# One attention block between two routed feed-forwards on one core: row scalars taken one at a time, the steps of the loop placed anew, and the first four tiles stacked together

## The edit

- GpSimd's scaling takes one scalar of each row and the constant 1.0 where it took two scalars of each row. VectorE forms the product (sum, times inverse, times lambda) itself, in two instructions of one element a row where there was one of two.
- GpSimd's shift of the short item is a product and a sum with a bias, where it was a difference and a product. VectorE forms that bias in a further small instruction for each step.
- Items are split and placed anew on all engines: energies in three parts, weighing in two, projections, output matrix and expert in two halves each, layernorm statistics in separate slots; the short item's energies come first. The lengths of the waits follow (three signals for the energies of a step where there were two).
- The four small products of the rotation become two of twice the width.
- In the prologue tiles 0 to 3 are turned into one buffer (in the place of tiles of the input that have been stored) and stacked together by 24 DMAs; tile 4 has 24 of its own as before.

```diff
-                    gp.tensor_scalar(... ex[j % 4][:, 1, lo:hi], esum[:, j, i, 0:1], gam[:, j, i:i + 1], ALU.mult, ALU.mult)
+                    gp.tensor_scalar(... ex[j % 4][:, 1, lo:hi], gam[:, j, i:i + 1], 1.0, ALU.mult, ALU.mult)
...
-                    gp.tensor_scalar(... df[j % 4][:, lo:hi], dmax[:, j, 0:1], rsum[:, j, 0, 0:1], ALU.subtract, ALU.mult)
+                    gp.tensor_scalar(... df[j % 4][:, lo:hi], rsum[:, j, 0, 0:1], dbias[:, j, 0:1], ALU.mult, ALU.add)
...
-                    dve.tensor_scalar(gam[:, j, :], rsum[:, j, :, 1], lam[:, ds(h, 1)], None, ALU.mult)
+                    for i in range(2):
+                        ins = dve.tensor_scalar(gam[:, j, i:i + 1], esum[:, j, i, 0:1], rsum[:, j, i, 1:2],
+                                                lam[:, ds(h, 1)], ALU.mult, ALU.mult)
...
+            def long_half(j, part):
+                return range(2) if part == 2 else (part ^ (j % 4 == 1),)
+            HALVES = (range(KT // 2), range(KT // 2, KT))
...
+                def stack_four():
+                    turned_out.wait(sp, TB * 3 - 1)
+                    for dst, order, c0, c1, done in ((ks, (0, 0, 1), CQ, NC, stacked_k),
+                                                     (qs, (0, 1, 0), 0, CQ, stacked_q)):
+                        to = dst[:, :, :].rearrange("p (r c i) n -> p r c i n", r=2, i=4)
+                        for j, part in enumerate(order):
+                            for i in range(4):
+                                sp.dma_start(to[j * D:(j + 1) * D, 0, :, i, :],
+                                             four[i * D:(i + 1) * D, part, c0:c1, :]).then_inc(done, 16)
...
                 load_again(0)
                 for g in range(2, NT // 4):
                     sp.wait_ge(x1_st[g], 16)
-                stack_first(0)
-                stack_first(1)
                 load(AHEAD)
-                stack_first(2)
-                stack_first(3)
-                stack_first(4)
+                stack_four()
+                for s in (stacked_q, stacked_k):
+                    sp.wait_ge(s, TB * 192 + 16)
+                stack(TB, None)
...
                 run_bodies(dve,
-                           [[(0, row_bias(1)), (0, row_bias(0))],
-                            [(1, inv_sums), (4, diff_bias), (1, gamma), (3, difference(0))],
-                            [(8, take_head), (3, difference(1))]],
+                           [[(0, row_bias(0)), (0, row_bias(1)), (0, row_bias(2)), (0, row_bias(3)),
+                             (1, inv_sums)],
+                            [(4, diff_bias(0)), (4, diff_bias(1)), (1, gamma)],
+                            [(3, difference(0)), (8, take_head), (3, difference(1))]],
...
                 run_bodies(ac,
-                           [[(7, probs(1)), (0, exps(1))],
-                            [(0, exps(0)), (6, probs(0))],
+                           [[(7, probs(1)), (0, exps(0))],
+                            [(0, exps(1)), (0, exps(2)), (6, probs(0)), (0, exps(3))],
                             [(5, shift)]],
...
                 run_bodies(pe,
-                           [[(0, energies(1)), (0, energies(0))],
-                            [(7, turn_diff(1)), (8, weigh)],
-                            [(6, turn_diff(0))]],
+                           [[(7, turn_diff(0))],
+                            [(0, energies(0)), (0, energies(1)), (8, weigh(0)), (8, weigh(1)),
+                             (0, energies(2)), (7, turn_diff(1))],
+                            []],
```

More of the change, by code:

```diff
@@ L232, in x1_at, with three @@
             return hall[:, at:at + n, :]
-        def three(eng, acc, a_hi, a_lo, b_hi, b_lo, first=True, last=True):
-            for k in range(KT):
+        def three(eng, acc, a_hi, a_lo, b_hi, b_lo, first=True, last=True, ks=range(KT)):
+            for k in ks:
                 eng.matmul(acc, a_hi(k), b_hi(k), start=first and k == 0, stop=False)
@@ L977, in program, with p_turned @@
                        .rearrange("p (a n) -> p a n", a=2))
-            p_turned = (turned[:, :, :, :], ex[3][:, :, :].rearrange("p a n -> p (a n)").bitcast(F16)
-                        .rearrange("p (a c s) -> p a c s", a=2, c=NC))
+            four = x1_at(AHEAD, NC).rearrange("p t e -> p (t e)").bitcast(F16).rearrange("p (a c s) -> p a c s", a=2, c=NC)
+            def p_turned(u):
+                return four[:, :, :, u * P:(u + 1) * P] if u < TB else turned[:, :, :, :]
             p_norms = (norms[:, 0:10], norms[:, 10:20])
@@ L1102, in _ @@
             def _(sp):
-                for s in (stacked_q, stacked_k, x2_st, y2_st):
+                for s in (x2_st, y2_st):
                     sp.sem_inc(s, 16)
+                for s in (stacked_q, stacked_k):
+                    sp.sem_inc(s, (TB - 1) * 192 + 16)
                 def load(u):
@@ L1205, in _, with row_bias @@
                 dve.memset(vs[:, :, :, D:DV], 1.0).then_inc(ones_set, 1)
-                def row_bias(i):
+                def row_bias(n):
                     def f(at):
                         j = at.j
[L1211 to L1215, removed]
+                        i, a = n < 2, n - 2 if n >= 2 else long_half(j, n)[0]
+                        if n < 3:
+                            e_done.wait(dve, at.units(3, n))
+                        part = energy(j, i)[:, a, :]
+                        dve.tensor_scalar(part, part, nesc[:, 0:1], None, ALU.mult, ALU.min,
+                                          accum_out=nbias[:, j, i, a:a + 1]).then_inc(bias_done.sem, 1)
                     return f
@@ L1243, in difference, with diff_bias, f @@
                     return f
[L1245 to L1249, removed]
+                def diff_bias(i):
+                    def f(at):
+                        j = at.j
+                        diff_done.wait(dve, at.units(2, i))
+                        dve.tensor_scalar(dbias[:, j, i:i + 1], dmax[:, j, i:i + 1], rsum[:, j, i, 0:1], -1.0,
+                                          ALU.mult, ALU.mult).then_inc(dbias_done.sem, 1)
+                    return f
                 def take_head(at):
@@ L1318, in prologue @@
                     stats(AHEAD)
+                    aggregate(AHEAD)
+                    variance(AHEAD)
                     normalise(AHEAD)
@@ L1333, in rotate @@
                     for r in range(2):
[L1334 to L1337, removed]
+                        ins = dve.tensor_tensor(
+                            o4[:, :, :, r, :], s4[:, :, :, 1 - r, :],
+                            n4[:, :, r, :].unsqueeze(1).broadcast_to([P, heads, 2, D // 2]), ALU.mult)
                     ins.then_inc(rope_v.sem, 1)
@@ L1646, in _ @@
                 run_bodies(gp,
[L1647 to L1654, removed]
+                           [[(5, shift), (2, mask)],
+                            [],
+                            [(2, scale(0)), (2, scale(1))]],
+                           {2: [square], 4: [post(head_root), post(low_heads), prep(rope_add(0))],
+                            5: [prep(rope_low(0))], 11: [prep(rope_add(1))], 13: [post(root2)],
+                            14: [prep(rope_low(1)), post(low2)], 17: [prep(rope_add(2))],
+                            18: [prep(rope_low(2))]},
+                           {20: [root], 23: [low]},
                            prologue,
@@ L1663, in _, with exps @@
                 ac.wait_ge(ones_set, 1)
-                def exps(i):
+                def exps(n):
                     def f(at):
                         j = at.j
+                        i, a = n < 2, n - 2 if n >= 2 else long_half(j, n)[0]
                         lo, hi = span(j, i)
[L1669 to L1673, removed]
+                        bias_done.wait(ac, at.units(4, n if n < 2 else 3))
+                        ac.activation(ex[j % 4][:, a, lo:hi], energy(j, i)[:, a, :], ACT.Exp,
+                                      bias=nbias[:, j, i, a:a + 1], scale=-1.0,
+                                      accum_out=esum[:, j, i, a:a + 1]).then_inc(exp_done.sem, 1)
                     return f
@@ L1788, in first_chunks @@
                     c0, c1 = CHUNKS[n]
+                    if u == 0 and n == 0:
+                        for g in range(AHEAD // 4, (AHEAD + NC - 1) // 4 + 1):
+                            ac.wait_ge(x1_st[g], 16)
                     rt_done.wait(ac, 3 * u + n)
-                    if u >= 2:
-                        ac.wait_ge(stacked_k if c0 >= CQ else stacked_q, (u - 1) * 192 + 16)
-                    ac.copy(p_turned[u % 2][:, :, c0:c1, :],
+                    ac.copy(p_turned(u)[:, :, c0:c1, :],
                             p_pair(P_C[n])[:, :, 0:(c1 - c0) * P].rearrange("p a (c s) -> p a c s", s=P))\
@@ L1907, in _, with energies @@
                     s.start(pe)
-                def energies(i):
+                def energies(part):
                     def f(at):
                         j = at.j
-                        if j == 0 and i == 1:
```

(58 more changed lines are left out.)

82 lines of the change are left out of this document (48 added, 34 removed).

## The computation

```python
x = x + 0.5 * ffn(layernorm(x))     # router, top-k tokens of 16 experts, one shared matrix
x = x + attention(layernorm(x))
x = x + 0.5 * ffn(layernorm(x))

# attention: 16 heads of width 32, 4 groups of keys and values
q, k = rope(q), rope(k)             # each head has two halves, a = 0 and 1
energy = einsum('bqhad,bkhad->bahqk', qd, kd)
scores = softmax(where(causal, NEG, energy) / sqrt(D))
diff = scores[:, 0] - lam * scores[:, 1]
diff = softmax(where(causal, NEG, diff))
att = einsum('bhqv,bvhd->bqhd', diff, v)
att = att * rsqrt(mean(att * att) + EPS) * rms_w * (1 - LAM_INIT)
out = att.reshape(b, s, E) @ Wo
```

## Where the time went without the edit

| | |
|---|---|
| median of three runs | 1805.55 us |
| profiled execution | 1807.81 us |
| its span | 1806.0 us |
| granted TensorE clock, mean over the span | 0.858 |
| TensorE matmul busy | 1472.8 us (82%) |
| VectorE busy | 1440.5 us (80%) |
| ScalarE busy | 1259.0 us (70%) |
| GpSimd busy | 1247.3 us (69%) |

### One profiled run, no edit

The page is one execution under the profiler, slowest core; times in us unless marked ns, Lnnn a source line. Parts: engine busy times, 40 slices in busy tenths (PEclk is TensorE's granted clock), DMA queues, the critical chain, the costliest instruction groups (busy, mean ns, idle before and its releaser), DMA issues. The chain is left out here.

```text
span 1806.0 us, 43973 instructions
## 1 busy us (share of the span) xinstructions
PE 1472.8 (82%) x10688; PEld 1044.2 (58%) x10688; DVE 1440.5 (80%) x5505; ACT 1259.0 (70%) x3426; POOL 1247.3 (69%) x1493
## 2 busy tenths in 40 slices
PE   3997644889889999999998989898989999898610
PEld 3543322667666666666666666666666777676310
DVE  5778525888888989898989898898989877874477
ACT  2353334887788888888888888888889866865320
POOL 4421443786788989898989898888889866665300
PEclk9999776887899999999989999999999866766855
DMA  8013322111111111111111111121211100001186
GB/s 310 1 57 120 122 58 46 30 35 33 34 44 46 47 45 49 50 48 46 49 45 45 45 45 51 45 52 46 53 46 48 43 24 17 22 18 36 42 323 250
DMA packets 178953, 115.99 MB, mean 64 GB/s; under 512 B 139089, under 2 KB 139473, under 8 KB 178898
## 3 DMA queue, kind: packets, MB, share of 16 engines
q1 hardware_dynamic: 178898, 115.34, 21.7%
HBM read 50.26 MB, written 33.55 MB: 46 GB/s over the span
## 5 line engine op out<-in xcount | busy, mean ns | idle before, releaser
L1671 ACT ACTIVATE ex<-bank,nbias 128x512 f32<-128x512 f32 (+3 forms) x1024 | 530.7, 543 | 85.5 <-DVE bank L1214 84.0
L1214 DVE TENSOR_SCALAR_CACHE_REDUCE bank<-bank,nesc 128x512 f32<-128x512 f32 (+3 forms) x1024 | 503.5, 552 | 96.5 <-PE bank L1929 95.4
L1959 PEld LDWEIGHTS bank<-vs,pr 128*128 128x128 f32 x2560 | 358.0, 219 | 14.5 <-issue 11.0
L1959 PE MATMUL bank<-vs,pr 128*128 (+1 forms) x2560 | 359.0, 293 | 6.3 <-issue 5.0
L1515 POOL TENSOR_SCALAR ex<-ex,esum,gam 128x128 f32<-128x128 f32 (+3 forms) x512 | 356.8, 707 | 0.0
L1927 PE MATMUL bank<-ks,hall 96*128 (+2 forms) x1024 | 261.9, 332 | 97.3 <-ACT ex L1671 71.6
L1688 ACT ACTIVATE pr<-bank 128x128 f32<-128x128 f32 (+3 forms) x512 | 231.7, 453 | 91.5 <-PE bank L1941 90.4
L1941 PE MATMUL bank<-cst,df 128*128 128x128 f32 x1280 | 266.3, 312 | 34.9 <-ACT pr L1688 34.9
L1239 DVE CUSTOM_DVE_ANT_0 df<-ex 128x128 f32<-128x128 f32 (+3 forms) x512 | 279.3, 560 | 10.6 <-POOL ex L1515 3.3
L1522 POOL TENSOR_SCALAR df<-df,dmax,rsum 128x128 f32<-128x128 f32 (+1 forms) x256 | 279.7, 1093 | 0.0
L1671 ACT ACTIVATION_READ_ACCUMULATOR ex<-bank,nbias 128x1 f32 x1024 | 225.7, 220 | 0.0
(11 more groups left out here) (358 smaller groups left out, 2935.9 us busy)
## 6 DMA issues: line engine op xcount, KB each, us to landing
hall<-turned SPq DMA_DIRECT2D x360, 64.0 KB, 2.1
x_dram<-hall SPq DMA_DIRECT2D x8, 1024.0 KB, 4.9
hall<-x_dram SPq DMA_DIRECT2D x8, 1024.0 KB, 14.7
c_y<-y_dram SPq DMA_DIRECT2D x8, 1024.0 KB, 14.8
out_dram<-hall SPq DMA_DIRECT2D x8, 1024.0 KB, 4.7
hall<-in_x SPq DMA_DIRECT2D x7, 1024.0 KB, 13.7
x<-x_dram SPq DMA_DIRECT2D x28, 256.0 KB, 2.6
x_dram<-x SPq DMA_DIRECT2D x28, 256.0 KB, 2.1
```

The costliest lines, as they stand in the source:

```text
L1214: dve.tensor_scalar(part, part, nesc[:, 0:1], None, ALU.mult, ALU.min, accum_out=nbias[:, j, i, a:a + 1]).then_inc(bias_done.sem, 1)
L1671: ac.activation(ex[j % 4][:, a, lo:hi], energy(j, i)[:, a, :], ACT.Exp, bias=nbias[:, j, i, a:a + 1], scale=-1.0, accum_out=esum[:, j, i, ...
L1959: mm = pe.matmul(bank[:, 7, t * DV:(t + 1) * DV], pr[j % 2][:, lo + k * P:lo + (k + 1) * P], val, start=(k == 0), stop=(k == t))
```

## On the chip

The kernel now needs 3.9% less time.

The changed kernel took 1737.45 us (median of four runs, 1733.46 to 1742.05), the kernel before 1805.99 us beside it; the ratio is 0.9608, with a 95% interval of 0.9582 to 0.9635, so 3.9% faster. One line of the text on the change has to be put right: what comes first in a step is not the short item's energies but one matrix of the long item, then the other, then both of the short one.

What follows compares the result with a forecast made beforehand. No engine alone was taken as the bound in the loop; each loses a few us a body waiting for another in its fixed order. 1805.5 - 20 (prologue) - 48 (loop) = 1737.5, predicted as 1738 us, range 1690 to 1785 us.

Steps and rivals of the forecast that it cites:

- GpSimd is relieved most: Loop, GpSimd: shift of a 256 wide item falls from 1243 to 608 ns, about 0.55 us a step, 4.4 us a body.
- VectorE pays: Loop, VectorE: second row-factor instruction (at most 366 ns) and one more bias (180 ns), together at most 4.4 us a body.
- 0.6 us on the rotation: Loop, VectorE: the wider rotation saves some 0.6 us a body, set against VectorE's added instructions.
- The smaller items close part of TensorE's 4 us of idle time a body and keep its clock up: Loop, TensorE: smaller items fill part of its 4 us idle a body and hold the clock; no separate gain given.
- Net of 1.5 us a body over 32 bodies: Whole loop: net gain of 1.5 us in each body, 48 us over 32 bodies.
- Prologue, 20 us: Before the loop: one buffer for four tiles removes ScalarE's first waits; first exponential about 20 us ahead of 286.95.
- The way to the other side: Loop: VectorE becomes the bound, 1 us a body or more lost, about 1818 us; slower by over 0.5%: chance 0.07.

## Looking back

### Why the number was right and its parts were not

Forecast were 1738 us, 20 from the prologue and 48 from the loop; measured were 1737.45 us. That they agree to a microsecond is luck: the prologue brought less than forecast and the loop more, and the loop's term stood on parts that the runs do not bear out one by one.

- **Main cause.** GpSimd's cheaper instruction forms, which pay only in the new order of the steps. With the order and the instruction counts of the changed kernel and GpSimd's old operands the kernel took 1779.6 us, with the new operands 1737.5: 42 of the 68.5 us are GpSimd's cheaper forms in the new order. The same new scalars in the old order made the kernel 6.4% slower (1913.8 us). The new order without the cheaper forms gave 1.5%, with the prologue's 0.65% and the price of VectorE's added instructions in it, so the order net of these is worth 13 to 15 us.
- **"GpSimd is relieved most", 0.55 us a step for the shift: right.** Its shift fell from 1243 to 550 ns for 256 columns and from 931 to 581 for 128, 0.52 us in the mean; the scaling gave 0.12 us an item besides, in the mean of its four lengths (932 to 688 ns for 512 columns, 918 to 794, 608 to 491, and 451 to 474 for 128), which had been left out. GpSimd's work in a full body fell from 38.0 to 31.9 us.
- **"VectorE pays" up to 4.4 us a body and comes close to the bound: the closeness right, the price wrong.** By the lengths of single instructions the row factor rose from 366 to 532 ns and the new bias is 195, so 0.36 us a step, 2.9 us a body. But small instructions overlap with their neighbours: in the trace of the changed kernel two biases last 0.30 us together and two row factors 0.45 us, and the time in which VectorE does nothing but these rose by 1.3 us a body (3.1 to 4.5). Counted in the same way, the wider rotation gave back 0.2 us, the subtraction 0.5 and two normalisations of 512 columns 0.5 (907 to 542 and 796 to 685 ns). So VectorE's busy time in a full body stayed (38.3 us before, 38.1 after), and it is now busy 96% of the time. (The forecast put 0.6 us on the rotation without a row for it; by lengths it is 0.8 us, from eight instructions of 279 ns and four of 206 to four of 414 and two of 279.) That VectorE might gain from a quieter GpSimd had been named only as a possibility. It does in the new order: with nothing but GpSimd's old operands put back (and a 60 ns shorter product on VectorE) the subtraction of 256 columns took 523 ns instead of 442 and that of 512 took 792 instead of 722. In the old order with the new scalars it went the other way, 1011 ns for 384 columns where it took 606, and VectorE rose to 40.8 us a body. The Trainium skill, page "SBUF — State Buffer", section "SBUF: two separate sides", says that VectorE operations with two SBUF inputs and GpSimd operations that read SBUF take one port pair in turn, each for its whole instruction; the subtraction reads two tiles, and its 523 to 442 and 606 to 1011 ns agree with that, though no run here shows the port itself.
- **"The smaller items close part of TensorE's 4 us of idle time a body and keep its clock up": right, and only a part of the gain.** TensorE's idle time fell from 3.9 to 2.7 us a full body and its granted clock rose from 0.94 to 0.99 over 900 to 1300 us, while its busy time fell by 2.2 us. Before, TensorE ran out of work near the end of a body and was then granted 1.2 GHz, and VectorE waited for it up to 2.5 us. A full body spent 5.6 us at 1.2 GHz before, 1.7 us in the new order with GpSimd's old operands, and 0.9 us after; it took 43.0, 41.6 and 39.6 us. The second of these steps is not the clock's: the bodies that stay at 2.4 GHz throughout take 41.3 us with the old operands and 39.4 us with the new ones. The first may well be: with 12 matrix products of 512 columns more in each body, put where TensorE stood idle, the old kernel has bodies of 41.5 us wherever the clock stays at 2.4 GHz, close to the 41.3 us of the new order. That is an argument and not a proof, since the products also shift the waits. Of six executions of that kernel four were 10 to 15 us faster than the kernel before on its chip and two 5 us slower (median 1799.5 us, ratio 0.9935), and the bodies were seen in one of the two. The same products in the changed kernel give 40.8 us, 0.7 us less than 41.5, but TensorE is busy 39.0 us of it, so this pair hides the part of the gain that is GpSimd's. The Trainium skill, page "TensorE: Matmul & The Clock Gate", section "HAM oscillation — how this bites in real kernels", reckons the loss at half of the time spent at 1.2 GHz. The old kernel with the products agrees (0.44 us for each us). The others do not: in the changed kernel a body with 3.4 us at 1.2 GHz took 40.2 us and one with none 39.4, so 0.24 us for each; in the old kernel the bodies took 43.8 us with 6.8 us and 41.5 us with 3.4 us, so 0.7 for each, or 1.1 when a body is measured from behind one slow stretch to behind the next (44.5 and 40.9 us). Half is no fixed price in this loop.
- **Net of 1.5 us a body over 32 bodies: the step that failed.** It was 3.4 us a body over 20 bodies, 66.9 us, nothing while the loop fills, and minus 5.7 us in the last seven bodies, where the clock is low in both kernels (0.76 over 1350 to 1643 us before, 0.74 over 1304 to 1566 us after). How much of the last is the change's is open: with the prologue's change alone, and so with the loop as before, the same seven took 6.5 us less than before. The single figure spread over all bodies hid both, and it treated the relief of GpSimd and the new places as terms that add up. They don't: the new scalars alone, which by the forecast's terms would have helped or cost little, cost 114 us on the chip that ran them.
- **Prologue, 20 us: mis-sized.** It was 16.4 us in the trace (first exponential at 270.5 us instead of 287.0), and 13.4 us, 0.65%, with the prologue's change alone. ScalarE's waits for single stacks went, 23.8 us in all, but some 5 us of short waits for TensorE, GpSimd and VectorE came up in their place, and the wait behind them grew from 18.0 to 21.6 us: the 24 larger DMAs are issued one after another, 8.2 and 13.0 us for twelve, the last one landed 7.1 us after its issue, and only then can the energies start.
- **The way to the other side**, VectorE as the bound with new waits for what it now makes for GpSimd, about 1818 us, was half right. With the new scalars in the old order the new waits came, GpSimd's shift waiting for its bias up to 6.1 us, and the kernel took 1913.8 us; but VectorE was busy 40.8 of 47.8 us a body and so was not the bound.

SyncE's queue in the prologue after, start and length:

```profile
241.78 8.23 SPq L1156 DMA_DIRECT2D ks<-hall  x12
250.05 12.97 SPq L1156 DMA_DIRECT2D hall<-hall  x12
```

What stays open: why the new scalars lose 6.4% in the old order. Moving the bias ahead of VectorE's wait gave back only about 23 us of 114. The lower clock (0.85 against 0.94) and VectorE's 2.5 us more work a body, mostly its slower subtraction, go with the loss. With the shift alone, with the bias moved ahead and with all new scalars the body grew by 2.4, 3.7 and 4.8 us over the old kernel's, and its time at 1.2 GHz by 4.1, 6.5 and 7.8 us, so about 0.6 us for each; which of the two drives the other isn't shown. The attempt to hold the clock by added products left it at 0.86, so the shares were not separated. How much of the old order's loss would go with its clock alone, without added work, wasn't tried either.

### What to carry to other kernels

Where all engines are 85 to 91% busy in a loop of fixed orders, as here, price a change of one engine's work only together with the place of the instructions that feed it: moving a scalar's work to VectorE gave 42 us in one order and cost 114 us in another. Look at the granted clock in stretches of a few us: here stretches at 1.2 GHz followed where TensorE had run out of work, and a body with one took 0.8 us more in the changed kernel and 3 us or more in the old one with added products. Don't add up lengths of small instructions that overlap: 2.9 us by lengths were 1.3 us of VectorE's time. When an experiment changes the number of instructions in a loop, look at the row of the instruction queue before comparing it.

### What the runs showed of the hardware that was not expected

- GpSimd's price depends on the form, not the size alone: for 256 columns with two scalars of each row, a difference and a product took 1243 ns, a product and a sum 550, two products 608, and one scalar with a constant 491. With a difference and a product, 256 columns cost 1243 and 128 columns 931, so the second 128 columns cost only 312. It depends on what runs beside it too: the scaling of 384 columns by two scalars took 918 ns in the old order and 658 in the new one, and that by one scalar 624 in the old order and 794 in the new one.
- A loop can load its instructions anew at every turn. Two instructions a step fewer on VectorE brought 42 packets on the instruction queue in 400 us, and VectorE stood 4.6 us at each turn; with the two instructions back there were none. The Trainium skill, page "Runtime: NRT & Kernel Launch", section "Instruction fetch mechanics", says that a taken branch whose target isn't in the engine's instruction memory must fetch it before going on; the trace agrees as far as the packets and the 4.6 us go. That the loads are VectorE's is inferred from where it stood.
- More work need not cost time: with 12 products of 512 columns added to each body four of six executions of the old kernel were 10 to 15 us faster than without them, and two 5 us slower.
